# Layers 2 and 3 of a sign-weight network as seven quadrant products, with the attention beside them regrouped

### What does this kernel compute?

```python
xn = layernorm(x)                                   # x: 2048 x 1024 for each core
q, k, v = split(xn @ in_proj_w.T)                   # 16 heads of 64, rotary embedding on q and k
attn = softmax(mask(q @ k.T / 8))                   # each token sees itself and the 249 tokens before
s = (attn @ v) @ out_proj_w.T
sign = lambda kb: where(kb, 1.0, -1.0)              # the weights are booleans
h = relu(s0 * (concat([xn, -xn]) @ sign(k0))) * 2   # layer 1: 2048 -> 4096
h = relu(s1 * (h @ sign(k1))) * 2                   # layer 2: 4096 -> 4096
out = x + s * silu(s2 * (h @ sign(k2)))             # layer 3: 4096 -> 1024
```

### Which lines change?

Layer 2's product is split into quadrants: two halves of 256 tokens, of 2048 inputs, and of 2048 outputs. Seven products of quadrants replace the eight, with sums of activation quadrants (`h1_sums`, VectorE) and of weight quadrants, and the quadrants of the result are put together from the seven by additions of PSUM and SBUF (`combine`, VectorE, and a copy by ScalarE). For each of 8 feature groups there are 7 products of 32 matmuls over 256 tokens. The four weight sums of a group are computed in block 0 from booleans (`wsum` on VectorE and `t_cast` on ScalarE), used there, and stored for the later blocks. Layer 3 is done the same way in blocks 1 to 3, with 7 products of 32 matmuls over 512 columns in place of 256 matmuls, and in the old way in block 0.

Scores for two heads and 256 tokens stand before every third product; the product of two heads with v for all 512 tokens stands as one run of matmuls before every sixth. The probabilities are transposed by a DMA transpose of 128x1536 f16 between SBUF buffers, 16 a block, and so is the normalized input of blocks 1 to 3. The q, k, v and output weights are loaded in f32 in block 0, cast by ScalarE and stored as bf16; later blocks load the bf16. Layer 1's weight difference is made by three integer operations. 24 matmuls on zeros stand at the start.

```diff
+F1_ORDER = [1, 6, 2, 7, 5, 4, 3]
+F2_ORDER = [1, 2, 5, 6, 7, 4, 3]
+QUAD = dict(a11=0, a21=1, a12=2, a22=3, s2=4, s3=5, s4=6)
+LEFT = {1: "a11", 2: "a12", 3: "s4", 4: "a22", 5: "a21", 6: "s2", 7: "s3"}
+BANK = {1: 0, 2: 0, 6: 1, 7: 1, 4: 1, 5: 2, 3: 2}
+RAW = {1: 0, 2: 2, 3: 3}
+TSUM = {5: 0, 6: 1, 7: 2, 4: 3}
...
+            def prob_transpose(b, s):
+                c, h = divmod(s, 2)
+                e.wait_ge(v_p, 32 * b + 2 * s + 2)
+                if 8 * b + c >= 2:
+                    e.wait_ge(p_av, 8 * b + c - 1)
+                dst = PT[c % 2][:, h * 1536:(h + 1) * 1536].rearrange("p (n t) -> p n t", n=12)
+                e.dma_start_transpose(dst, Pb[s % 2][:]).then_inc(s_pt[c % 2][h], 16)
...
+            def load_stage(n):
+                kind, j = WP_ORDER[n]
+                if n >= 4:
+                    e.wait_ge(a_cast, n - 3)
+                elif n >= 2:
+                    e.wait_ge(v_xn, 2 * (n - 1))
+                e.dma_start(stage[n % 4][:], dwp.ap()[wp_row(kind, j)]).then_inc(s_stage[n % 4], 16)
...
+            def store_p(n):
+                kind, j = WP_ORDER[n]
+                t = wp_tile(kind, j)
+                e.wait_ge(a_cast, n + 1)
+                e.dma_start(dwb.ap()[wp_row(kind, j)], ringP[t][:].bitcast(BF16)).then_inc(s_pst[t], 16)
...
+            def scores(b, s):
+                c = s // 2
+                for j in range(2):
+                    i = 2 * (s % 2) + j
+                    n = 32 * b + 2 * s + j
+                    f = first_col(b, i)
+                    for hh in range(2):
+                        bk = 3 + 2 * j + hh
+                        wait_bank(bk)
...
+            def attend(b, c):
+                for h in range(2):
+                    e.wait_ge(*pt_done(b, 2 * c + h))
...
-            def prob_transposes(b, p):
...
-                for hh in range(2):
-                    for o in range(f, 384, 128):
-                        ins = e.transpose(ps[6][:].bitcast(F16)[:, hh * 384 + o:hh * 384 + o + 128],
-                                          Pb[n % 2][:, hh * 384 + o:hh * 384 + o + 128], ident[:])
-                ins.then_inc(p_pt, 1)
+            def product(b, g, m):
+                w_no = wg(b, g)
+                if b == 0:
...
+                        e.wait_ge({6: a_t2, 7: a_t3, 4: a_t4}[m], 2 * g + 2)
+                    w = {1: ring_tile(("r", g, 0)), 2: y_tile(g), 3: ring_tile(("r", g, 3)),
+                         4: ring_tile(("r", g, 2)), 5: ring_tile(("r", g, 1)), 6: x2_tile(g), 7: x3_tile(g)}[m]
...
+                        ring_wait(e, key)
...
+                    e.wait_ge(a_s1, w_no + 1)
+                elif m == 7:
+                    e.wait_ge(d_s2, w_no + 1)
+                elif m == 4:
+                    e.wait_ge(d_s3, w_no + 1)
+                elif m == 3:
+                    e.wait_ge(d_c22, w_no + 1)
+                w = w[:].bitcast(F8)
+                a = quad(h1, LEFT[m])
+                fresh = m in (1, 6, 5)
+                for fc in range(2):
+                    for kc in range(16):
+                        col = (fc * 16 + kc) * 128
+                        ins = e.matmul(ps[bk][:, fc * 256:fc * 256 + 256], w[:, col:col + 128],
+                                       a[:, kc * 256:kc * 256 + 256],
+                                       start=fresh and fc == 0 and kc == 0, stop=fc == 1 and kc == 15,
+                                       skip_group_check=True)
...
+            def product2(b, c, m):
+                w_no = wg2(b, c)
+                bk = 3 * c + BANK[m]
...
+                a = quad(h2, LEFT[m]) if m in (1, 2, 4, 5) else quad(h1, {6: "a12", 7: "a11", 3: "a22"}[m])
+                fresh = m in (1, 6, 5)
+                for kc in range(16):
...
+                    w = ring_tile(key)[:].bitcast(F8)
+                    ins = e.matmul(ps[bk][:], a[:, kc * 256 + c * 128:kc * 256 + c * 128 + 128],
+                                   w[:, kc % 8 * 512:kc % 8 * 512 + 512], start=fresh and kc == 0, stop=kc == 15,
...
+                for t in range(56):
+                    g, pos = divmod(t, 7)
+                    if t % 3 == 0 and t // 3 < 16:
+                        if t == 0:
+                            e.wait_ge(v_rope, 16 * b + 16)
+                            e.wait_ge(a_v, 8 * b + 8)
+                        scores(b, t // 3)
+                    if t % 6 == 4 and t >= 10:
+                        attend(b, (t - 10) // 6)
+                    product(b, g, F1_ORDER[pos])
+                if b == 0:
+                    for n in range(8):
+                        for k in OP_BEFORE0.get(n, []):
+                            outproj(0, k)
+                        plain2(n)
+                    outproj(0, 7)
+                else:
+                    for k in range(14):
+                        for n in OP_BEFORE.get(k, []):
+                            outproj(b, n)
+                        product2(b, k % 2, F2_ORDER[k // 2])
...
+            def cast(n):
...
+                e.copy(ringP[t][:].bitcast(BF16), stage[n % 4][:]).then_inc(a_cast, 1)
...
+            def exps(b, s, j):
...
+                if j == 0 and 16 * b + s >= 2:
+                    e.wait_ge(*(pt_done(b, s - 2) if s >= 2 else pt_done(b - 1, s + 14)))
...
+            def f1_evict(b, g, m):
...
+                if m == 1:
+                    e.wait_ge(p_w, f1_done(b, g, 1))
+                    if w_no >= 2:
+                        e.wait_ge(a_r21, w_no - 1)
+                    e.copy(s1[par][:], ps[0][:]).then_inc(a_s1, 1)
+                elif m == 2:
+                    e.wait_ge(p_w, f1_done(b, g, 2))
...
+            def t_cast(g, which, half):
+                cols = slice(half * 2048, half * 2048 + 2048)
...
+                e.activation(t[:, cols].bitcast(F8), t[:, cols], AF.Copy, bias=bias, scale=2.0,
+                             saturate=False).then_inc(s, 1)
...
+            def diff(dst, plus, minus, done):
+
+                mark(e.tensor_tensor(dst, plus, minus, op=ALU.bitwise_xor))
+                settle()
+                mark(e.scalar_tensor_tensor(dst, minus, 1, dst, op0=ALU.logical_shift_left, op1=ALU.bitwise_or))
+                settle()
+                e.tensor_scalar(dst, dst, 6, None, op0=ALU.logical_shift_left).then_inc(done, 1)
...
+            def wsum(g, q):
+                r = [ring_tile(("r", g, qi)) for qi in range(4)]
+                x3, x2, y = x3_tile(g), x2_tile(g), y_tile(g)
...
+                    mark(e.tensor_scalar(x3[:].bitcast(U32), r[3][:].bitcast(U32), 0x02020202, None,
+                                         op0=ALU.bitwise_or))
+                    settle()
+                    e.tensor_tensor(x3[:].bitcast(U16), x3[:].bitcast(U16), r[1][:].bitcast(U16),
+                                    op=ALU.subtract).then_inc(v_x3, 1)
+                elif q == 2:
...
+                    e.tensor_tensor(x2[:].bitcast(U16), x3[:].bitcast(U16), r[0][:].bitcast(U16),
+                                    op=ALU.add).then_inc(v_x2, 1)
+                elif q == 3:
...
+                    signs(y[:].bitcast(U32), r[2][:].bitcast(U32), v_raw)
...
+                    mark(e.tensor_scalar(r[2][:].bitcast(U32), r[2][:].bitcast(U32), 0x04040404, None,
...
+                    e.tensor_tensor(r[2][:].bitcast(U16), r[2][:].bitcast(U16), x2[:].bitcast(U16),
+                                    op=ALU.subtract).then_inc(v_x4, 1)
+                elif q == 4:
+                    diff(r[1][:].bitcast(U32), r[1][:].bitcast(U32), r[0][:].bitcast(U32), v_t1)
+                elif q == 5:
+                    e.wait_ge(v_t1, g + 1)
+                    signs(r[0][:].bitcast(U32), r[0][:].bitcast(U32), v_raw)
+                elif q == 6:
+                    signs(r[3][:].bitcast(U32), r[3][:].bitcast(U32), v_raw)
+
...
+            def h1_sums(b, g):
...
+                mark(e.tensor_sub(t3, a11, a21))
+                settle()
+                mark(e.tensor_add(a21, a21, a22))
+                settle()
+                mark(e.tensor_sub(t2, a21, a11))
+                settle()
+                e.tensor_sub(t4, a12, t2).then_inc(v_h1, 1)
...
+            def combine(b, w_no, m, bk, done):
...
+                e.wait_ge(p_w, done)
+                if m == 6:
+                    e.wait_ge(a_s1, w_no + 1)
...
+                    e.tensor_add(s2[par][:], s1[par][:], ps[bk + 1][:]).then_inc(d_s2, 1)
+                elif m == 7:
...
+                    e.tensor_add(s3[par][:], s1[par][:], ps[bk + 1][:]).then_inc(d_s3, 1)
+                elif m == 5:
+                    e.wait_ge(d_s3, w_no + 1)
+                    e.tensor_add(s3[par][:], s3[par][:], ps[bk + 2][:]).then_inc(d_c22, 1)
+                elif m == 4:
+                    e.tensor_add(s1[par][:], s1[par][:], ps[bk + 1][:]).then_inc(d_c21, 1)
+                elif m == 3:
+                    e.tensor_add(s2[par][:], s2[par][:], ps[bk + 2][:]).then_inc(d_c12, 1)
...
+                for t in range(56):
```

(242 more changed lines are left out.)

1290 lines of the change are left out of this document (807 added, 483 removed).

### Where does the old version spend its time?

One profiled execution on the slowest core, in us unless ns is written; L12 is line 12 of the kernel. 1 busy time (PEld: TensorE's weight loads), 2 busy tenths in 40 slices (PEclk: granted clock), 3 DMA queues, 4 the chain that ended last, 5 costly groups with the idle time before them and its releaser, 6 DMA issues.

```text
span 1743.7 us, 25413 instructions; the slowest of 8 cores (1740.3 to 1743.7 us)
## 1 busy us (share of the span) xinstructions
PE 1696.1 (97%) x9088; PEld 772.4 (44%) x9088; DVE 592.0 (34%) x1518; ACT 508.8 (29%) x1048; POOL 51.9 (3%) x100
## 2 busy tenths in 40 slices
PE   1999999999999999999999999999999999999998
PEld 0444444444444444444444444444444444444443
DVE  2872233331244332332134433333214442232312
ACT  1223333331123333332122343333202233333311
POOL 0000000000001000000000100000000010000000
PEclk9999999999999999999999999999999999999999
DMA  7776222222855322222365622222256552222212
GB/s 162 191 164 177 85 74 83 65 71 64 194 106 115 103 85 73 75 71 62 115 158 103 144 83 64 74 84 61 73 133 141 103 125 67 63 72 61 73 49 73
DMA packets 50490, 171.75 MB, mean 99 GB/s; under 512 B 6208, under 2 KB 6336, under 8 KB 50368
## 3 DMA queue, kind: packets, MB, share of 16 engines
q1 hardware_dynamic: 38592, 128.17, 23.6%
q0 software_dynamic: 11776, 41.95, 13.9%
HBM read 191.07 MB, written 12.58 MB: 117 GB/s over the span
## 4 chain that ended last, share of the span: by engine, by line
PE 97%; DMA 1%; ACT 0%; SPq 0%; issue 0%; DVE 0%; ACTq 0%; DVEq 0%
PE ps L467 52%; PE ps L483 13%; PE ps L418 13%; PE ps L444 6%; PE ps L431 3%; PE ps L395 3%; PE ps L363 2%; PE ps L378 2%; PE ps L348 2%; DMA mask<-c_mask 1%; PE ps L333 0%; ACT v L564 0%; SPq L250 0%; SPq L243 0%; DVE xr L610 0%
## 5 line engine op out<-in xcount | busy, mean ns | idle before, releaser
L467 PE MATMUL ps<-h,ringF 128*128 128x512 f16 x4096 | 948.8, 380 | 0.0
L467 PEld LDWEIGHTS ps<-h,ringF 128*128 128x128 fp8e4 x4096 | 389.5, 98 | 452.6 <-issue 18.6
L684 DVE CUSTOM_DVE_ANT_0 T<-ps,mask 128x384 f32<-128x384 f32 (+2 forms) x256 | 126.4, 530 | 640.3 <-PE ps L348 640.3
L520 ACT ACTIVATE h<-ps,sg 128x512 f16<-128x512 f32 x128 | 88.0, 688 | 614.3 <-PE ps L467 614.3
L418 PE MATMUL ps<-xn,ringF 128*128 128x512 f16 x1024 | 230.1, 379 | 0.0
L483 PE MATMUL ps<-ringF,h 128*128 128x512 fp8e4 x1024 | 224.4, 379 | 0.0
L531 ACT ACTIVATE P<-T,mng 128x384 f16<-128x384 f32 (+2 forms) x256 | 150.3, 588 | 31.5 <-DVE mng L684 30.7
L559 ACT ACTIVATE h<-ps,sg 128x512 f16<-128x512 f32 x128 | 88.0, 687 | 237.0 <-PE ps L418 237.0
L418 PEld LDWEIGHTS ps<-xn,ringF 128*128 128x128 fp8e4 x1024 | 100.2, 98 | 120.8
L483 PEld LDWEIGHTS ps<-ringF,h 128*128 128x128 f16 x1024 | 99.5, 98 | 119.7
L624 DVE TENSOR_SCALAR ringF<-ringF 128x1024 uint32<-128x1024 uint32 x160 | 109.6, 691 | 85.4 <-DMA ringF<-k 85.4
(11 more groups left out here) (42 smaller groups left out, 666.8 us busy)
## 6 DMA issues: line engine op xcount, KB each, us to landing
ringF<-k SPq DMA_DIRECT2D x160, 512.0 KB, 3.7
ringP<-wp POOLq DMA_DIRECT2D x64, 512.0 KB, 7.3
ringF<-w0s SPq DMA_DIRECT2D x24, 512.0 KB, 8.2
xb<-x SPq DMA_DIRECT2D x16, 512.0 KB, 5.2
ob<-x POOLq DMA_DIRECT2D x32, 256.0 KB, 10.8
out<-ob SPq DMA_DIRECT2D x32, 256.0 KB, 5.0
ringF<-k0a SPq DMA_DIRECT2D x8, 512.0 KB, 5.9
ringF<-k0b SPq DMA_DIRECT2D x8, 512.0 KB, 7.7
```

The lines of the kernel that those rows point to most:

```text
L467: ins = e.matmul(ps[bk][:], w[:, kc * 128:(kc + 1) * 128], h1[:, kc * 512:(kc + 1) * 512], start=kc == 0, stop=kc == 31)
L520: e.activation(h2[:, m * 512:(m + 1) * 512], ps[m % 3][:], AF.Relu, scale=sg[:, 1:2]).then_inc(a_main, 1)
L684: e.tensor_tensor_reduce(Tb[n % 2][:, hh * 384 + f:hh * 384 + 384], ps[4 + hh][:, f:384], mask[:, f:384], scale=-0.125, scalar=3.0e38, op0 ...
```

### What were the times without the change?

| what | value |
|---|---|
| device time, median of 3 runs | 1745.83 us (1745.48 to 1746.07) |
| profiled execution, span of the slowest core | 1743.7 us (all cores 1740.3 to 1743.7 us) |
| TensorE matmul busy | 1696.1 us, 97% |
| VectorE busy | 592.0 us, 34% |
| ScalarE busy | 508.8 us, 29% |
| mean DMA rate | 99 GB/s |
| granted clock, every core | 1.000, the level of 2.4 GHz |

### What was predicted before the run?

The prediction took TensorE to bound the kernel. Removing about 180 us and adding 80 us of charges gave 1746 - 180 + 80 = 1646 us; it predicted 1640 us, between 1585 and 1720, with chance 0.89 for faster.

### Faster or slower?

Change in run time: -8.4%.

The changed kernel took 1600.23 us (median; 1597.84 to 1601.29 us), the kernel before 1745.65 us in the same comparison: a ratio of 0.9165, with a 95% interval of 0.915 to 0.9179. That is 145 us less, where 106 us less were forecast; the time lies inside the range given. A fourth execution, in a slower state in which the cores of one die are granted a lower clock, took 1750.66 us and is left out of these figures.

A forecast was written before the change was run, and what follows sets the result against it.

The forecast's parts named there:

- Seven products for eight at the same price per column: Layer 2: 4096 matmuls of 512 columns at 221 ns become 7168 of 256 at half that, 113 us less.
- Layer 3: Layer 3 in blocks 1 to 3: 96 fewer matmuls, 21 us less.
- The transposes: Transposes of the probabilities leave TensorE: worth 35 to 61 us, taken as 45 us less.
- The risk that was named: DMA transpose of 128x1536: at 16 us against 10.6 us, 64 uses add 350 us, about 1990 us; slower had chance 0.09.
- The charges in block 0: Block 0 gives time back: 35 us for transfers, 15 us before the first weight sums, 20 us of stalls.
- 35 us for transfers: Phase A of block 0: some 34 MB take about 138 us against about 100 us of matmuls, charged 35 us.
- 15 us ahead of the first weight sums: Block 0, before layer 2 can start: VectorE must make the first weight sums, charged 15 us.
- 20 us of stalls inside layer 2: Layer 2 of block 0: VectorE's weight sums, additions and softmax, with ScalarE's casts, charged 20 us of stalls.
- The transfer limit: Phase A of block 0: 187 GB/s at a DMA share of 0.76 taken to mean about 246 GB/s when full.
- The later stage changes: Stage changes after block 0's layer 2: charged 10 us.

### Why was the prediction right, and where it was wrong?

**The main cause.** The kernel became 145 us faster because layer 2's stages (the products of layer 2 with the attention laid between them) lost 169.7 us of matmuls on TensorE, which has next to no idle time there: none before, 1.5 us of 212.6 us after in block 1. Of that, by the starts of matmuls, 109 us are the eighth product that is not done, 39 us the transposes of probabilities that left TensorE, 5 us the transposes of the next blocks' input, 10 us the products with v in longer runs, and 7 us the scores, which take 256 matmuls in place of 352 for the same number of columns. The other stages together gave 22.3 us of it back, net.

**Seven products for eight at the same price per column: right.** 113 us were forecast from 4096 matmuls of 512 columns at 221 ns becoming 7168 of 256 at half of that; the trace shows 222.1 ns and 111.5 ns, 109 us less. With one product in each group done twice, so that there were eight, the stage of block 1 took 240.6 us instead of 212.6 us, and its 2048 half-size matmuls needed 227.7 us where the 1024 of full size had needed 227.4 us. So splitting into halves of 256 columns cost nothing, and the 98 ns weight load of every matmul stayed hidden. Inside a run of products the matmuls start 110.3 ns apart (10.59 us for 96). The Trainium skill, "TensorE: Matmul & The Clock Gate", section "Back-to-back issue gap", gives N / 2.4 + 2.5 ns as the gap of an isolated matmul at full clock, from which an estimate for 256 columns is 109 ns; the trace agrees, though these matmuls come in a stream and each has its own weight load.

**Layer 3: right.** 21 us were forecast, 22.2 us measured in blocks 1 to 3.

**The transposes: right in kind.** 45 us were forecast for those of the probabilities, between 35 us by the chain and 61 us by their busy time; the trace shows 39 us by their starts, and 5 us for the inputs' transposes, which were given no price. With 720 matmuls of that size put back, the four stages were 36 us longer and the kernel 30.4 us. The risk that was named, a DMA transpose too slow for its 10.6 us, did not come: one landed after 5.2 us (median). It was not far off in block 0, where the longest took 13.7 us and, in the run with another order of phase A, 17.0 us, with 2.9 us of waiting on TensorE.

**The longer runs: not in the prediction.** The products with v were given no gain. They went from 48.5 to 33.1 ns each, and with only them cut back into runs of 6 the kernel took 1616.6 us instead of 1600.2. By the starts, the four stages grew by 12.0 us in these matmuls and by 9.5 us in layer 2's products, which the runs interrupt more often. The gain of 7 us on the scores was not in the prediction either; no run takes it back by itself.

**The charges in block 0: the step that failed most.** The prediction charged 35 us for transfers that phase A of block 0 (layer 1 with q, k and v) would wait for, 15 us ahead of the first weight sums and 20 us of stalls inside layer 2, 70 us. Phase A of block 0 took 19.3 us more, its layer 3 4.2 us more and the start 14.1 us less, together 9.4 us; layer 2 of block 0 ran in 211.7 us, as fast as in the other blocks. Three terms were wrong.

The transfer limit was taken as about 246 GB/s, from 187 GB/s at a share of 0.76; the first three slices after show 284 to 303 GB/s. What TensorE did wait for in this phase A, apart from the weight sums, is one wait of 7.9 us for ScalarE. ScalarE itself had stood 14.7 us in front of a cast, until a store had left the cast's buffer. Behind this wait and behind that at the start, another 10 us of work ran at a granted clock of 0.50 (1.2 GHz), which cost an estimated 5 us, half of it. The two waits (us in total, times, longest), then the two stretches (us, busy us and count by engine, clock in the third column from the right):

```profile
PE ps L654 <- ACT h L935: 7.9, 1, 7.9
```

```profile
ACT ringP L926 <- DMA wps<-ringP: 14.7, 1, 14.7
```

```profile
28.50:33.00 4.50, 4.50 (x11) 1.61 (x12) 0.00 (x0) 0.69 (x1) 1.06 (x2) 0.50 0.98 325
64.60:70.50 5.90, 5.88 (x14) 2.09 (x15) 1.70 (x4) 3.62 (x5) 1.33 (x3) 0.50 0.70 175
```

The 15 us ahead of the first weight sums were 8.4 us, one wait of TensorE that counts in phase A. And the load on VectorE was taken for stalls of 20 us, though it stayed under TensorE's time: 151 us of 212 us busy. Inside layer 2 of block 0 the trace shows one wait of TensorE, of 0.8 us.

The start was not in the prediction. Its 14.1 us come, by the trace, from ScalarE: its first instruction stood behind the load of the mask in the kernel before, until 31.24 us, and begins at 7.55 us in the kernel after. No run tests this by itself. (The matmuls on zeros ahead of phase A are 42 in the trace, not 24.) ScalarE's first instruction, first of the kernel before, then after (start us, busy us):

```profile
31.24 1.28 ACT L507 ACT_TABLE_LOAD   x1 [31.24 <-DMA mask<-c_mask]
```

```profile
7.55 1.28 ACT L906 ACT_TABLE_LOAD   x1 [7.55 <-DVE lnst L1102]
```

**The later stage changes: charged too little.** 10 us were allowed; phase A of blocks 1 to 3 took 35.1 us more. The first q and k weights of a block sit in the same queue behind the stores of the block before. They were issued right behind the last store, at 437.4, 826.0 and 1211.5 us. That is 2.7, 7.9 and 7.9 us after the last output projection, which reads the buffers that they go to, and they landed 11.0, 6.9 and 6.2 us later. In the kernel before, the stores went through another queue, and the first of these loads was issued 22 us ahead of phase A. No run moves the loads alone. TensorE's waits of the kernel after (us in total, times, longest), the last store and the loads of block 1, and its matmuls at the start of that block (start us, busy us):

```profile
PE ps L673 <- DMA ringP<-wps: 25.6, 3, 10.4
PE ps L767 <- DVE ringF L1136: 15.4, 8, 8.4
```

```profile
436.87 0.54 POOL L546 DMA_DIRECT2D out<-ob  x1 [6.08 <-DVE ob L1309]
437.43 2.31 POOL L504 DMA_DIRECT2D ringP<-wps  x4
```

```profile
435.62 2.54 PE L654 MATMUL ps<-xn,ringF 128*128 128x512 f16 x11
448.55 3.57 PE L673 MATMUL ps<-xn,ringP 128*128 128x512 f16 x8 [10.38 <-DMA ringP<-wps]
451.91 2.36 PE L654 MATMUL ps<-xn,ringF 128*128 128x512 f16 x8
```

After the wait of 10.38 us the 8 matmuls take 3.36 us up to the next start, about twice the usual 1.73 us (8 times 215.8 ns): the granted clock had fallen to the lower level, 1.2 GHz, while TensorE was idle. With six more layer 1 units put ahead of that wait the kernel took 1573.6 us, and phase A of the three blocks 301.4 us instead of 330.0; with the wait filled by matmuls that nothing reads, which holds the clock but not the wait, 1593.9 us. So of the 35 us, 29 are the wait with its clock, and the clock alone is some 5 to 6 (4.7 us in these phases, 6.3 us in the kernel's time). The remaining 6 us no run explains.

In sum: gains of 180 us were forecast and 192 us came in layers 2 and 3; losses of 80 us were forecast and 44.5 us came, net of the start, in other places than charged. Two errors in the losses partly cancelled: 61 us too much was charged to block 0 (14.1 us of that is the start, which no term named) and 25 us too little to the later stage changes. That the time lies inside the range, 15 us above its lower end of 1585 us, is in part luck: with the 10 us that were allowed for the later stage changes it would have been about 1575 us. The forecast of 1640 us was also 6 us below the prediction's own sum, 1646 us.

### What carries over to other kernels?

Where an engine is busy all the time, a change that lowers its count of instructions is worth count times pace, read from the starts in the trace; the other engines' added work costs only where it ends last, so compare it with the bounding engine's time in that stage before charging for it. Look for the losses at the joints between stages: here a weight load queued behind the stores of the block before cost 29 us where 10 us were allowed, and doing work that needs no such load first brought it back.

### What did the runs show of the hardware?

Products with v go in pairs, two heads in the two halves of the array's columns. In runs of 24 they start 33.1 ns apart, in runs of 6 48.5 ns; 128 columns alone took 55.8 ns (the transposes of before). An estimate from 6 x 48.5 = 291 ns and 24 x 33.1 = 794 ns: 28 ns for each and 123 ns for each run. The single starts show the same: the two of a pair start 3 to 4 ns apart, the next pair 53 ns later, the last matmul of a run is followed by layer 2's after 152 ns. The matmul of layer 2 ahead of a run is followed by it after 202 ns in place of 109 ns, so that a run costs some 90 ns more than the 123 ns. The Trainium skill, "TensorEngine Tiling (Array Packing)", section "Key Properties", says that different tiles can work in parallel and that a change of tiling mode drains the engine; the starts of a pair and the gaps at both ends of a run agree with that, though no run here changes the mode alone.

A granted clock at half after a wait costs less than the length of its stretch suggests: it fell while TensorE was still idle, so that of three stretches of 10.2, 10.2 and 6.8 us only 12.9 us held work. Half of that is an estimate of the loss, 6.5 us; filling the waits with matmuls brought back 4.7 us in these phases and 6.3 us of the kernel's time.
